# Normalising scale by a power on GpSimd, image 3's statistics on ScalarE, bias added ahead by GpSimd for two images, and a new order of the work

**Profiler page.** One profiled execution on the slowest core, in us unless ns is written; L12 is line 12 of the kernel. 1 busy time (PEld: TensorE's weight loads), 2 busy tenths in 40 slices (PEclk: granted clock), 3 DMA queues, 4 the chain that ended last, 5 costly groups with the idle time before them and its releaser, 6 DMA issues.

```text
span 98.8 us, 2462 instructions; the slowest of 8 cores (98.0 to 98.8 us)
## 1 busy us (share of the span) xinstructions
PE 85.5 (86%) x984; PEld 47.2 (48%) x984; DVE 72.9 (74%) x151; ACT 42.7 (43%) x80; POOL 20.0 (20%) x37
## 2 busy tenths in 40 slices
PE   0299899889799999999999999999999999997300
PEld 0253344343574546646867675437744564452000
DVE  0378895999999797999789767303777879989700
ACT  6088272399969839999260301347020030002000
POOL 7834790000532000800710000002600000000000
PEclk9999999999999999999999999999999999999975
DMA  2989999999999500000060062400099648899790
GB/s 57 278 190 271 325 337 293 341 358 336 332 328 339 231 11 7 0 7 0 0 239 7 0 239 61 185 0 0 7 374 358 223 157 329 319 343 343 293 350 31
DMA packets 6731, 19.51 MB, mean 197 GB/s; under 512 B 576, under 2 KB 1728, under 8 KB 5952
## 3 DMA queue, kind: packets, MB, share of 16 engines
q1 hardware_dynamic: 6720, 19.35, 58.2%
HBM read 9.91 MB, written 9.44 MB: 196 GB/s over the span
## 4 chain that ended last, share of the span: by engine, by line
PE 62%; DMA 14%; SPq 8%; DVE 7%; issue 3%; DVEq 0%
PE ps L902 19%; PE ps L940 16%; DMA X<-x 14%; PE ps L874 13%; PE ps L926 8%; SPq L288 5%; DVE records L613 3%; PE ps L864 2%; DVE X L705 2%; DVE X L707 2%; PE ps L853 1%; SPq L291 1%; PE ps L820 1%; PE ps L844 1%; SPq L299 1%
## 5 line engine op out<-in xcount | busy, mean ns | idle before, releaser
L705 DVE SCALAR_TENSOR_TENSOR X<-ps,out_bias,X 128x288 f32<-128x288 f32 (+2 forms) x32 | 16.4, 514 | 9.9 <-PE ps L940 9.6
L940 PE MATMUL ps<-Y,const 64*64 64x288 f32 (+2 forms) x256 | 21.0, 419 | 1.1 <-DVE X L707 0.8
L644 DVE TENSOR_REDUCE feats<-X 128x3 f32<-128x768 f32 (+1 forms) x12 | 20.8, 1737 | 0.3 <-DMA X<-x 0.3
L408 POOL TENSOR_TENSOR f_lo<-f,f_hi 128x384 f16<-128x384 f32 (+1 forms) x6 | 9.3, 1548 | 46.4 <-ACT f L503 46.3
L514 ACT ACTIVATE Y<-ps 128x288 f32<-128x288 f32 (+2 forms) x16 | 5.9, 408 | 29.0 <-PE ps L926 29.0
L874 PE MATMUL ps<-X,wcn_t 128*64 128x384 f32 x96 | 17.6, 495 | 0.3 <-DVE wcn_t L667 0.3
L707 DVE SCALAR_TENSOR_TENSOR X<-ps,out_bias,X 128x288 f32<-128x288 f32 (+2 forms) x32 | 16.3, 508 | 0.0
L613 DVE BATCH_NORM_STATS2 records<-X 128x6 f32<-128x384 f32 x24 | 11.6, 548 | 0.6 <-DMA X<-x 0.5
L432 ACT ACTIVATE unused<-X 128x768 bf16<-128x768 f32 (+1 forms) x6 | 8.9, 1485 | 7.1 <-DMA X<-x 7.1
L940 PEld LDWEIGHTS ps<-Y,const 64*64 64x64 f32 x256 | 7.6, 131 | 8.6 <-DVE X L707 5.1
L799 PE MATMUL ps<-zeros 128*32 128x448 f16 x44 | 11.4, 417 | 0.3 <-DMA X<-x 0.3
(11 more groups left out here) (87 smaller groups left out, 82.1 us busy)
## 6 DMA issues: line engine op xcount, KB each, us to landing
X<-x SPq DMA_DIRECT2D x6, 1152.0 KB, 18.3
out<-X SPq DMA_DIRECT2D x12, 576.0 KB, 4.2
X<-x SPq DMA_DIRECT2D x5, 384.0 KB, 7.4
out<-X SPq DMA_DIRECT2D x4, 384.0 KB, 3.9
out<-X SPq DMA_DIRECT2D x4, 192.0 KB, 3.8
X<-x SPq DMA_DIRECT2D x2, 192.0 KB, 9.2
const<-consts SPq DMA_DIRECT2D x1, 201.5 KB, 3.3
const<-consts SPq DMA_DIRECT2D x1, 135.5 KB, 7.7
```

Source lines behind the costliest of these rows:

```text
L408: nc.gpsimd.tensor_tensor(f_lo[:, n, rows, LEFT:LEFT + SIDE], f32[:, n % 2, FCROWS * c0:FCROWS * c1], f_hi[:, n, rows, LEFT:LEFT + SIDE], ...
L644: nc.vector.tensor_reduce(feats[:, n, t, K * k0:K * k1].rearrange("p (k l) -> p k l", k=k1 - k0), rows, AX.XY, ALU.max).then_inc(maxima[n], 1)
L705: nc.vector.scalar_tensor_tensor(out=rows[:, 0], in0=new[:, 0], scalar=out_bias[:, t:t + 1], in1=rows[:, 0], op0=ALU.add, op1=ALU.add)
L940: mm = nc.tensor.matmul(ps[m, bank + s, 0:cols], wft[lanes, t, m], Y[lanes, n, at], start=True, stop=True)
```

**Old kernel.**

- median of 3 runs: 101.6 us (100.97 to 101.95)
- the profiled execution: 100.63 us, its slowest core's span 98.8 us
- spans of the 8 cores: 98.0 to 98.8 us
- PE busy: 85.5 us (86%)
- DVE (VectorE) busy: 72.9 us (74%)
- ACT (ScalarE) busy: 42.7 us (43%)
- POOL (GpSimd) busy: 20.0 us (20%)
- HBM read, written: 9.91 MB, 9.44 MB

**Task.**

```python
def _gn(v, G=32, eps=1e-05):
    ...
    m = jnp.mean(g, axis=(2, 3, 4), keepdims=True)
    s = jnp.var(g, axis=(2, 3, 4), keepdims=True)
    return ((g - m) / jnp.sqrt(s + eps)).reshape(v.shape)

def _L0_conv_ref(x, Wc, bc, Wkk, bkk, Wck, bck, b_ad, Wf, bf):
    ...
    f = jax.nn.relu(jnp.einsum('oc,nchw->nohw', Wc, x) + bc[None, :, None, None])
    gk1 = jax.nn.relu(jnp.mean(x, axis=(2, 3)) @ Wc.T + bc)
    g_kern = (gk1[:, :, None] * Wkk[None, None, :] + bkk[None, None, :]).reshape(N, Cm, k, k)
    xm = x.reshape(N, C, k, H // k, k, W // k).max(axis=(3, 5))
    sk = jax.nn.relu(jnp.einsum('oc,nckl->nokl', Wc, xm) + bc[None, :, None, None])
    gs = jnp.stack([g_kern, sk], axis=2)
    dynW = jax.nn.relu(jnp.einsum('oj,ncjkl->nockl', Wck, gs) + bck[None, :, None, None, None])
    ...
    y = jax.vmap(conv_one)(f, dynW) + b_ad[None, :, None, None]
    out = jnp.einsum('oc,nchw->nohw', Wf, y) + bf[None, :, None, None]
    return out

x = x + _L0_conv_ref(_gn(x), ...)
```

**Modification.** The square root and the four small VectorE operations behind it become one Identity on ScalarE (variance plus eps) and, on GpSimd, a power of -1/2 and the multiplication with the weights. Both halves of image 3 get their statistics from ScalarE. For images 2 and 3 GpSimd adds the output bias to X in place, once the projection and the block maxima have read it, and VectorE then adds a whole unit in one operation. The lists of all engines have a new order, some units change their pair of banks, and image 0's features and dynamic weights come ahead of its projection on TensorE.

The diff, without most declarations:

```diff
-PADS = 13
+PADS = 14
...
+        exponent = sb("exponent", [P, HALVES])
...
+        biased = [[sem(f"biased_{n}_{t}") for t in range(HALVES)] if n in (2, 3) else None for n in range(N)]
...
+        ON_ACT = {(1, 0), (2, 0), (3, 0), (3, 1)}
+
+        PRE_ADDED = (2, 3)
...
             store(0, 2)
             store(1, 2)
             store(2, 0)
+            store(0, 3)
+            store(1, 3)
             store(2, 1)
-            store(1, 3)
             store(2, 2)
+            store(2, 3)
             store_unit(3, 0, 0)
-            store(0, 3)
             store_unit(3, 0, 1)
             store_unit(3, 1, 0)
             store_unit(3, 1, 1)
-            store(2, 3)
             store_unit(3, 2, 0)
             store_unit(3, 2, 1)
             store_unit(3, 3, 0)
...
+            def pre_add(n, pair, t):
+
+                pool.wait_ge(bias_known, 1)
+                pool.wait_ge(f_mm[n], FCHUNKS)
+                pool.wait_ge(maxima[n], MAXIMA[n])
+                r = chunk_rows(n, 2 * pair)[0]
+                k = chunk_rows(n, 2 * pair)[1] + chunk_rows(n, 2 * pair + 1)[1]
+                at = X[:, n, t, PAR * SIDE * r:PAR * SIDE * (r + k)]
+                nc.gpsimd.tensor_tensor(at, at, out_bias[:, t:t + 1].to_broadcast([P, PAR * SIDE * k]), ALU.add) \
+                    .then_inc(biased[n][t], 1)
+
+            def normalise(n):
+
+                pool.wait_ge(pads_zero, 5)
+                pool.wait_ge(var_ready[n], 1)
+                nc.gpsimd.tensor_tensor(scale[:, n, :], var[:, n, :], exponent[:], ALU.pow).then_inc(scale_ready[n], 1)
+                pool.wait_ge(scale_ready[n], 1)
+                pool.wait_ge(scaled_in, 1)
+                shape = [P, HALVES, CM]
+                nc.gpsimd.tensor_tensor(wcn_t[:, n], wct[:], scale[:, n, :].unsqueeze(2).to_broadcast(shape), ALU.mult) \
+                    .then_inc(wcn_ready[n], 1)
...
             weight_bounds()
             row_weights()
             tables()
+            normalise(0)
             f_low(0, 0, 1)
             f_low(0, 1, 2)
             output_weights()
+            normalise(1)
             f_low(0, 2, 3)
             f_low(1, 0, FCHUNKS)
+            normalise(2)
+            pre_add(2, 0, 0)
+            normalise(3)
             f_low(2, 0, FCHUNKS)
+            pre_add(2, 0, 1)
+            pre_add(3, 0, 0)
+            pre_add(3, 1, 0)
             f_low(3, 0, FCHUNKS)
+            pre_add(3, 0, 1)
+            pre_add(2, 1, 0)
+            pre_add(3, 1, 1)
+            pre_add(2, 1, 1)
...
-            nc.scalar.activation(spare[:, 1:2], spare[:, 0:1], ACT.Sqrt)
+            nc.scalar.activation(spare[:, 1:2], spare[:, 0:1], ACT.Square)
...
-                    act.wait_ge(act_stats[halves[-1]], 1)
+                    act.wait_ge(act_stats[halves[-1]], halves.count(halves[-1]))
...
-            def deviation_root(n):
+            def variance(n):
                 act.wait_ge(pads_zero, 4)
                 act.wait_ge(squares_mm[n], 1)
-                nc.scalar.activation(std[:, n, :], stat(VAR_AT), ACT.Sqrt, scale=-1.0, bias=eps[:]) \
-                    .then_inc(std_ready[n], 1)
+                nc.scalar.activation(var[:, n, :], stat(VAR_AT), ACT.Identity, scale=-1.0, bias=eps[:]) \
+                    .then_inc(var_ready[n], 1)
...
             deviations(0)
-            deviation_root(0)
+            variance(0)
             half_mean(1, 0)
+            bias(0)
             half_square(1, 0)
             weights_high(0, OUT_BANK)
-            bias(0)
             f_high(0, 0, 1)
             f_full(0, 0, 1)
             f_high(0, 1, 2)
             f_full(0, 1, 2)
             deviations(1)
+            variance(1)
             f_high(0, 2, 3)
-            deviation_root(1)
             half_mean(2, 0)
+            f_full(0, 2, 3)
             y_out(0, 0)
-            f_full(0, 2, 3)
+            bias(1)
             y_out(0, 1)
-            bias(1)
             half_square(2, 0)
+            f_high(1, 0, FCHUNKS)
+            f_full(1, 0, FCHUNKS)
             weights_high(1, OUT_BANK)
             deviations(2)
-            deviation_root(2)
-            f_high(1, 0, FCHUNKS)
-            f_full(1, 0, FCHUNKS)
-            half_mean(3, 0)
-            bias(2)
             y_out(0, 2)
             y_out(0, 3)
+            variance(2)
+            half_mean(3, 0)
             half_square(3, 0)
+            bias(2)
+            y_out(1, 0)
+            half_mean(3, 1)
+            y_out(1, 1)
+            half_square(3, 1)
             f_high(2, 0, FCHUNKS)
+            deviations(3)
+            variance(3)
             f_full(2, 0, FCHUNKS)
-            y_out(1, 0)
-            y_out(1, 1)
+            y_out(1, 2)
+            bias(3)
             weights_high(2, OUT_BANK)
-            deviations(3)
-            y_out(1, 2)
+            f_high(3, 0, FCHUNKS)
             y_out(1, 3)
-            deviation_root(3)
+            f_full(3, 0, FCHUNKS)
             y_out(2, 0)
-            weights_high(3, OUT_BANK)
-            bias(3)
             y_out(2, 1)
-            f_high(3, 0, FCHUNKS)
-            f_full(3, 0, FCHUNKS)
+            weights_high(3, F_BANK)
...
-            steps = [0]
-
-            def step(ins):
-                steps[0] += 1
-                ins.then_inc(norm_step, 1)
-                dve.wait_ge(norm_step, steps[0])
-
-            def normalise(n):
-
-                dve.wait_ge(std_ready[n], 1)
-                root, part_a, part_b, scale = (norm[:, n, q, :] for q in range(4))
-                step(nc.vector.reciprocal(root, std[:, n, :]))
-                step(nc.vector.scalar_tensor_tensor(out=part_a, in0=stat(VAR_AT), scalar=EPS, in1=root,
-                                                    op0=ALU.subtract, op1=ALU.mult))
-                step(nc.vector.scalar_tensor_tensor(out=part_b, in0=part_a, scalar=0.5, in1=root,
-                                                    op0=ALU.mult, op1=ALU.mult))
-                step(nc.vector.scalar_tensor_tensor(out=scale, in0=part_b, scalar=1.5, in1=root,
-                                                    op0=ALU.add, op1=ALU.mult))
-                shape = [P, HALVES, CM]
-                dve.wait_ge(scaled_in, 1)
-                nc.vector.tensor_tensor(wcn_t[:, n], wct[:], scale.unsqueeze(2).to_broadcast(shape), ALU.mult) \
-                    .then_inc(wcn_ready[n], 1)
...
-                dve.wait_ge(bias_known, 1)
-                nc.vector.scalar_tensor_tensor(out=rows[:, 0], in0=new[:, 0], scalar=out_bias[:, t:t + 1],
-                                               in1=rows[:, 0], op0=ALU.add, op1=ALU.add)
-                nc.vector.scalar_tensor_tensor(out=rows[:, 1], in0=new[:, 1], scalar=out_bias[:, t:t + 1],
-                                               in1=rows[:, 1], op0=ALU.add, op1=ALU.add).then_inc(result[n], 1)
+                if n in PRE_ADDED:
+                    dve.wait_ge(biased[n][t], c // 2 + 1)
+                    nc.vector.tensor_tensor(rows, new, rows, ALU.add).then_inc(result[n], 1)
+                else:
+                    dve.wait_ge(bias_known, 1)
+                    nc.vector.scalar_tensor_tensor(out=rows[:, 0], in0=new[:, 0], scalar=out_bias[:, t:t + 1],
+                                                   in1=rows[:, 0], op0=ALU.add, op1=ALU.add)
+                    nc.vector.scalar_tensor_tensor(out=rows[:, 1], in0=new[:, 1], scalar=out_bias[:, t:t + 1],
+                                                   in1=rows[:, 1], op0=ALU.add, op1=ALU.add).then_inc(result[n], 1)
...
             join(0, 1)
             block_maxima(0, 1, 1, 2)
-            normalise(0)
             block_maxima(0, 1, 2, 3)
             centre(0)
+            features(0)
             block_maxima(1, 0)
-            features(0)
             half_strips(1, 1)
             output_bias()
             weights_low(0, OUT_BANK)
             block_maxima(1, 1)
-            normalise(1)
+            half_strips(2, 1)
             centre(1)
-            half_strips(2, 1)
+            block_maxima(2, 0)
             features(1)
-            block_maxima(2, 0)
+            block_maxima(2, 1)
             weights_low(1, OUT_BANK)
-            normalise(2)
-            block_maxima(2, 1)
-            unit(0, 0, 0, OUT_BANK)
+            unit(0, 0, 0, F_BANK)
+            centre(2)
+            unit(0, 0, 1, OUT_BANK)
+            unit(0, 1, 0, OUT_BANK)
+            unit(0, 1, 1, F_BANK)
+            block_maxima(3, 0)
+            unit(0, 2, 0, OUT_BANK)
+            unit(1, 0, 0, OUT_BANK)
+            features(2)
             block_maxima(3, 1)
-            centre(2)
-            half_strips(3, 1)
-            features(2)
-            unit(0, 0, 1, OUT_BANK)
-            unit(0, 1, 0, F_BANK)
-            block_maxima(3, 0)
+            unit(1, 0, 1, OUT_BANK)
             weights_low(2, OUT_BANK)
-            unit(1, 0, 0, F_BANK)
-            unit(0, 1, 1, OUT_BANK)
-            normalise(3)
             centre(3)
```

(247 more changed lines are left out.)

**Outcome.** Slower: a run takes 8.7% more time than it did.

| | before | changed |
|---|---|---|
| median | 101.78 us (100.97 to 102.04, 4 runs) | 110.42 us (109.62 to 110.73, 4 runs) |
| ratio | | 1.0874, 95% interval 1.0789 to 1.0959 |
| spans of the 8 cores in the profiled execution | 98.0 to 98.8 us | 106.6 to 108.5 us |
| mean granted TensorE clock of the cores | 0.976 to 0.990 | 0.841 to 0.857 |

The change made the kernel 8.7% slower; faster was forecast. The ratios compare fast executions alone: one that is over 1.5% above the fastest of its kernel, or in which one die is clearly behind the other at a lower clock, is left out. The low clock is not the changed kernel's alone: on the chip of the later runs the kernel before had one pair of cores at 0.84 in 3 of 13 timed executions, which took 112.1 to 112.7 us.

The account below looks back on a forecast made before the run. TensorE's matmuls were taken to bound 30 to 80 us, VectorE's additions the stretch behind 80. About 2 us of tail and 0.5 us of additions gave -2.5 us, against 0.3 us of stalls: 99.4 us, range 97.8 to 101.4.

Parts of the forecast that it names:

- The start is unchanged: it hangs on the load of image 1: Start of the kernel: no change in time, because it waits for the load of image 1.
- from 30 to 80 us TensorE is busy without a gap: TensorE from 30 to 80 us: its own matmuls bound the kernel, and the change removes none of them.
- fewer output units behind the first-pair convolution of image 3: TensorE's tail: 9 units instead of 13 there, 2.3 us moved forward, of which its backlog can give back about 2.
- single additions on VectorE: Units of images 2 and 3: one addition of about 0.6 us replaces 0.42 plus 0.33, saving 0.5 us in all.
- -2.2 us after stalls: Whole kernel: the sum of -2.5 us, less 0.3 us taken for new stalls.
- need not hold the end: DMA stores at the end: they start earlier too, so they need not delay it; no size given.
- GpSimd's addition of 1152 columns: Output bias on GpSimd: eight additions of 2.2 us, some 18 us, ahead of f_low and the units needing them.
- the chain at about its old cost: The chain on GpSimd costs about what the one on VectorE did.
- ScalarE's longer list: Second half of image 3's statistics, about 4.3 us, just fits between image 1's first outputs and f of image 2.
- VectorE's pace: Behind 80 us: two VectorE additions per unit set the pace; eight output matmuls take 0.88 us, sixteen earlier 1.13.
- The stalls that I named as the strongest way to a slower kernel: ScalarE's passes and GpSimd's additions idle TensorE some 4 us near 50 to 62 us: 103.2 us; slower given 0.09.

Follow-up runs that it names:

- the kernel before with that order: The kernel before with TensorE doing image 0's features, shift and dynamic weights first, then its 24 projection matmuls in one block: 106.25 us, ratio 1.0525.

**Why the prediction was wrong.**

**The main cause is TensorE's granted clock, which the new order of image 0's start brings down to 0.81 at about 25 us for the rest of the kernel.** Measured together on one chip, the changed kernel took 110.75 us; with nothing but image 0's start put back in its old order it took 99.32 us, where the kernel before took 102.28 (ratio 0.9738, 0.9662 to 0.9814). The mean clocks were 0.85 on the four low cores in the first and 0.975 to 1.000 on all cores in the second. That the order of the start brings the clock down is shown on that chip; what in the start does it is not.

- *The step that failed: "The start is unchanged: it hangs on the load of image 1", and with it the durations of before taken for the whole kernel.* The start's end hardly moved: the next matmuls began at 25.3 us in the kernel before and at 25.9 us on a core of the changed kernel that kept the full clock. But on the way there TensorE did image 0's 24 projection matmuls in one block of 4.09 us, begun within 0.9 us on all cores (20.4 to 21.3 us, each counted from the core's own first instruction), instead of three groups of 1.5 us with thinner work between them. As it ended the clock went to 0.81. I read the clock column of the trace before, all 1.00 up to the last slices, as a property of the chip, and not as one of the order of the work, and so put the clock at nothing in the sum, where it came to some 11 us.
- *What it cost.* Between the two orders of the start lie 11.4 us (110.75 and 99.32). In one execution of the changed kernel cores 1 and 7 never were at 0.81 and ended at 95.7 and 96.3 us, while the four cores at 0.81 from 25 us on ended at 107.8 to 108.1: 11.5 to 12.4 us. At 0.81 sixteen output matmuls take 1.35 us, at 1.00 they take 1.13. I had said that from 30 to 80 us TensorE is busy without a gap and bounds the kernel; so it is in the changed kernel too, and therefore the slower clock shows in the time.
- *Which part of the start it is.* Filling the thin stretch of small matmuls and waits ahead of the block with eight matmuls of zeros, the block whole, left 110.17 us on the same chip as the 99.32; five matmuls of zeros between the thin stretch and the block left 110.95. So it is not the thin stretch alone, nor the step from it to the block, and the whole block is what mainly remains of the start that was put back. With those five zeros the block began 0.8 us later and the clock fell 1.0 us later (means of the eight cores), so the fall goes with the block and not with a fixed time. But in one execution two cores ran the whole block at full clock, in 4.09 us, and did not fall. That zeros between its three parts keep the clock (103.06 us, clocks 0.962 to 0.996) was measured on another chip, on which the variant with the whole block and the filled stretch kept the clock as well but for short stretches (100.73 us; behind the block only two of its cores fell, for 3.5 us). It therefore does not prove the block guilty by itself; this stays open, as the block was not parted on the chip that shows the fall. So do the lists of ScalarE and VectorE at the start, each of which went back by one item in the run that put the start back.
- *The size of the gain forecast for the rest was there, in part by luck.* I had summed -2.5 us from fewer output units behind the first-pair convolution of image 3 and single additions on VectorE, and -2.2 us after stalls. With the start put back the ratio of 0.9738 is -2.7 us; on the other chip the same kernel gained 1.1 us (medians of 100.0 against 101.06). And it is divided otherwise than I had it. On core 4 of the run of 99.32 us the last addition on VectorE ended 66.9 us after the first matmul behind the start (25.93 to 92.80 us), in the kept trace of the kernel before 67.8 us (25.31 to 93.11): 0.9 us, where I had some 2.2 after stalls. From that addition to the end of the span it took 4.0 us instead of 5.2: the DMA engines, busy at 0.93 from 80 to 90 us in both, have less left (0.62 over the last 7 us against 0.80 over the last 8). I had said of the stores only that they "need not hold the end". The start ended 0.6 us later. That is 1.5 us in all (spans of 96.8 and 98.3 us); the rest of the 2.7 us no trace can divide, as none of the kernel before was kept from that measurement, and the two traces compared are not from one measurement.
- *The smaller terms.* One addition of 128 x 384 took 0.55 us (0.6 forecast). GpSimd's addition of 1152 columns took 2.11 us (2.2 forecast), its chain of power and multiplication 0.7 and 0.4 us. For image 0's weights TensorE waited 0.64 us instead of 0.29, where I had the chain at about its old cost. With the start put back TensorE waited 0.7 us in two waits for ScalarE's copies of Y, at 84.5 and 90.8 us, where the kernel before has no such wait; ScalarE was busy 0.87 us from 80 to 90 us, so this points to the new order of units and not to ScalarE's longer list. I had taken eight output matmuls in 0.88 us for VectorE's pace. But TensorE waited for its additions only 0.8 us in all in the kernel before, and with the start put back the same 0.88 us stand behind a wait for ScalarE. The stalls that I named as the strongest way to a slower kernel, 4 us near 50 to 62 us, did not come, and a slower kernel came by a way that I had not listed.

The Trainium skill, "TensorE: Matmul & The Clock Gate", has in its Part 1, in the warning on the peak-current limiter, that dense matmuls on three or more cores of a die take the clock to 13/16, and that it is held while the load lasts. The trace of the changed kernel agrees in the level (0.81) and in the hold (from 25 us to the end of the matmuls); in three variants of it on another chip 0.81 went again after 3.5 to 15 us with TensorE still busy without a gap, and in the kept trace of the kernel before, with TensorE busy for over 68 of the 70 us from 20 to 90 us on every core, it never came. The same warning says that the whole die goes down; here the traces differ: in one execution of the changed kernel cores 0 and 1 kept their clock while cores 2 and 3 did not, and the measurement decides.

**What to carry to other kernels.**

When a kernel on all cores is bound by TensorE, compare the granted clock of before and after first, and expect that a reordering can change it: a long block of full f32 projection matmuls, started on all cores at once, is a risk that the same matmuls in shorter groups between other work showed less (on the chip that showed the fall in none of 4 executions with the start put back, and on one pair of cores in 3 of 13 of the kernel before). A reordering is best forecast with two outcomes, one at each clock. And a variant that "cures" a clock problem has to be measured together with the kernel that has it, on the same chip: one cure here took 100.7 us on one chip and 110.2 us on another, on which the real one took 99.3.

**What the runs showed of the hardware.**

- A level of 0.81 exists between TensorE's two levels of 2.4 and 1.2 GHz. In the three traced executions of the changed kernel it began at 24.4 to 25.8 us on every core that had it, from 1.0 us before the end of the projection block to 0.9 us behind it, and it lasted for the rest of the matmuls. In three variants of it on another chip, one of them with the start put back, 0.81 came on some cores for 3.5 to 15 us and went again, under the same dense work.
- Cores go down or stay up in neighbouring pairs (0 and 1, 2 and 3, and so on): in 8 of the 15 executions of the changed kernel one or two pairs had mean clocks of 0.90 or more and all other cores 0.86 or less, and never a single core. At half clock, 1.2 GHz, a core can stand alone: core 0 fell to it in the block while core 1 stayed at 1.00.
- The clock at half and the clock at 0.81 are different events. Waits of 1.53 and 1.94 us among small matmuls were followed by half clock (0.54 and 0.61 as means of two windows of 2 us), and after it by 1.00; the kernel before with that order took 106.25 us, a cost of 5.2 us, without ever standing at 0.81 in the trace.
- On GpSimd raising 128 x 2 numbers to a power took 0.70 to 0.71 us (means of four), more than the multiplication of 128 x 128 behind it (0.40 us).
